# Third phase: where VectorE takes the score maxima of the next group's first stream

## What was changed

VectorE takes the maxima of the next group's stream 0 between the two streams' `add_out`, and those of stream 1 after both, where it took the two together. The programs of the other engines stay as they are.

```diff
                 add_out(0)
+                if following is not None:
+                    maxima(0, "s2", 0)
                 add_out(1)
                 dve.sem_inc(sem("x_done"), 1)
                 if following is not None:
-                    for u in streams:
-                        maxima(0, "s2", u)
+                    maxima(0, "s2", 1)
                 dve.wait_ge(sem("norm_rows_free"), g + (PRIMED + GROUPS))
                 for u in streams:
                     apply(u, 6, xrows, lambda t: NX[:, t, 0:D], "out_normed")
```

## The computation

```python
x = x + _L1_ffn_ref(...)                       # second phase: routed experts
x = x + _L2_xattn_ref(_layernorm(x), ctx_1024, mask_BxS2_bk0, ...)
x = x + _L2_ffn_ref(_layernorm(x), ...)
x = x + _L3_xattn_ref(_layernorm(x), ctx_1024, ...)
x = x + _L3_ffn_ref(_layernorm(x), ...)        # last phase: routed experts

def _L2_xattn_ref(query, key_value, key_mask, ...):
    Q = query @ Wq + bq; K = key_value @ Wk + bk; V = key_value @ Wv + bv
    scores = einsum('bqh,bkh->bqk', Q, K) / sqrt(hid)
    scores = where(key_mask[:, None, :], scores, -1e9)
    attn = softmax(scores, axis=-1)
    return einsum('bqk,bkh->bqh', attn, V) @ Wo + bo

def _L3_xattn_ref(inputs, context_sequence, ...):
    att = attention_head(inputs, inputs, inputs, ..., use_mask=True)
    norm = layer_norm(att + inputs, gamma, beta)
    att2 = attention_head(context_sequence, context_sequence, att, ..., use_mask=False)
    norm2 = layer_norm(att2 + norm, gamma, beta)
    ff = leaky_relu(norm2 @ W1 + b1, 0.2) @ W2 + b2
    return relu(layer_norm(ff + norm2, gamma, beta))
```

## Baseline

| what | value |
| --- | --- |
| median of 3 runs | 1595.13 us (1588.75 to 1598.43) |
| profiled execution, its own time | 1593.3 us |
| its span in the profile | 1591.5 us |
| mean granted TensorE clock | 0.888 of full |
| busy: TensorE matmul / VectorE / ScalarE / GpSimd | 1311.4 / 829.9 / 449.5 / 289.1 us |
| third phase in the trace | about 820 to 1150 us |
| turns from one group to the next | near 901, 986 and 1070 us |
| VectorE's maxima line in all (L2545) | 24 instructions, 424 ns each |

### One profiled run, no edit

One profiled execution on the slowest core, in us unless ns is written; L12 is line 12 of the kernel. 1 busy time (PEld: TensorE's weight loads), 2 busy tenths in 40 slices (PEclk: granted clock), 3 DMA queues, 4 the chain that ended last, 5 costly groups with the idle time before them and its releaser, 6 DMA issues.

```text
span 1591.5 us, 25724 instructions
## 1 busy us (share of the span) xinstructions
PE 1311.4 (82%) x8174; PEld 1072.9 (67%) x8186; DVE 829.9 (52%) x2347; ACT 449.5 (28%) x1130; POOL 289.1 (18%) x307
## 2 busy tenths in 40 slices
PE   5777587587559897898977878878699999999997
PEld 3554354354348676788855656656589999999996
DVE  2249868868876867212244757585752222222222
ACT  2635226226222333111233332323221111111111
POOL 2010012012020002000124244451521111111111
PEclk9887678678679999999988898988799999999999
DMA  9995032032066376888511001010478888888884
GB/s 338 353 294 134 0 106 103 0 108 100 0 238 215 111 282 236 292 283 290 196 32 40 14 27 54 27 40 1 182 252 303 327 313 306 323 313 305 325 316 146
DMA packets 116319, 291.53 MB, mean 183 GB/s; under 512 B 8192, under 2 KB 90528, under 8 KB 101024
## 3 DMA queue, kind: packets, MB, share of 16 engines
q1 hardware_dynamic: 106032, 273.00, 48.8%
q0 software_dynamic: 10224, 17.77, 4.4%
HBM read 218.84 MB, written 71.90 MB: 183 GB/s over the span
## 4 chain that ended last, share of the span: by engine, by line
PE 49%; issue 20%; DVE 14%; DMA 6%; POOL 6%; ACT 3%; SPq 2%; DVEq 0%; POOLq 0%; ACTq 0%
PE bank L847 45%; DMA work<-in_moe 4%; DVE work L2539 2%; POOL expert_rows_in L2922 2%; DVE stats L1802 2%; PE bank L946 1%; ACT work L1481 1%; DMA expert_rows_out<-att_rows 1%; POOL rstd L2887 1%; DVE x_stream L2539 1%; PE bank L1194 1%; PE bank L1153 1%; ACT norm_cols L1621 1%; DVE work L1796 1%; POOL work L2965 1%
## 5 line engine op out<-in xcount | busy, mean ns | idle before, releaser
L847 PE MATMUL bank<-norm_cols,work 128*128 128x128 f32 x3424 | 423.8, 278 | 24.9 <-DMA work<-in_moe 16.8
L847 PEld LDWEIGHTS bank<-norm_cols,work 128*128 128x128 f32 x3424 | 413.7, 194 | 39.6 <-issue 27.6
L1796 DVE TENSOR_TENSOR extra<-bank,span 128x256 f32<-128x256 f32 x202 | 85.2, 424 | 381.3 <-ACT span L1580 381.3
L847 PE MATMUL bank<-work,extra 128*128 128x256 f32 x808 | 208.4, 382 | 0.1
L1580 ACT ACTIVATE span<-bank 128x256 f32<-128x256 f32 x202 | 77.6, 384 | 438.2 <-PE bank L847 438.2
L847 PEld LDWEIGHTS bank<-work,extra 128*128 128x128 f32 x808 | 139.1, 192 | 11.3 <-issue 0.4
L3077 POOL DMA_INDIRECT out_x<-att_rows,slot_token x39 | 60.7, 1557 | 341.8 <-ACT att_rows L1590 287.5
L847 PE MATMUL bank<-norm_cols,weights 128*128 128x128 f32 (+2 forms) x480 | 102.1, 373 | 18.2 <-ACT norm_cols L1621 11.4
L2887 POOL TENSOR_TENSOR rstd<-var_eps,neg_half 128x4 f32<-128x4 f32 x18 | 18.3, 1018 | 503.3 <-DVE var_eps L1808 503.3
L847 PEld LDWEIGHTS bank<-norm_cols,weights 128*128 128x128 f32 x480 | 77.7, 220 | 36.9 <-ACT norm_cols L1621 16.7
L847 PE MATMUL bank<-weights,norm_cols 128*128 128x512 f32 (+1 forms) x192 | 83.9, 582 | 8.3 <-ACT norm_cols L1621 5.5
(11 more groups left out here) (362 smaller groups left out, 2004.3 us busy)
## 6 DMA issues: line engine op xcount, KB each, us to landing
work<-in_moe SPq DMA_DIRECT2D x38, 2048.0 KB, 8.2
work<-in_moe SPq DMA_DIRECT2D x70, 1024.0 KB, 9.4
expert_rows_in<-zero SPq DMA_DIRECT2D x3, 5590.0 KB, 47.1
expert_rows_in<-zero SPq DMA_DIRECT2D x3, 5504.0 KB, 36.1
expert_rows_out<-zero SPq DMA_DIRECT2D x3, 5504.0 KB, 22.5
work<-in_moe SPq DMA_DIRECT2D x31, 512.0 KB, 5.8
weights<-in_moe SPq DMA_DIRECT2D x8, 1024.0 KB, 5.4
att_cols<-expert_rows_in SPq DMA_DIRECT2D x39, 130.0 KB, 2.0
```

The lines of the kernel that those rows point to most:

```text
L847: return pe.matmul(o, l, r, start=a, stop=z)
L1796: return dve.tensor_tensor(o, a, b, op)
```

## Expected

No engine was full; a chain through all engines (maxima, exponentials, transposes, matmuls) set the pace in the third phase. Turns of 2.8, about 3.0 and some 3.5 us made about 9 us: 1586 us expected, between 1580 and 1594.

## Timing with the edit

The kernel now needs 0.68% less time.

| | before | after |
| --- | --- | --- |
| median (6 runs each) | 1595.03 us (1588.75 to 1598.43) | 1583.32 us (1579.61 to 1587.30) |
| ratio, 95% interval | | 0.9932, 0.9908 to 0.9957 |
| profiled execution: own time, span | 1593.3, 1591.5 us | 1583.31, 1581.5 us |

A forecast was written before the change was run, and what follows sets the result against it.

The forecast's parts named there:

- VectorE loses nothing: At a turn, stream 1's steps come 0.4 us later, but the one maximum behind them ends where the second ended before.
- the gain is less than TensorE's wait: First turn: ScalarE's copy, after stream 1's exponentials, moves only 902.70 to about 902.4 us; 2.8 of 3.5 us gained.
- The sum: Three turns from group to group give 2.8, about 3.0 and some 3.5 us, about 9 us in all.
- the third turn: Stream 0's weighted sum there ran at the lower clock, 1.83 against 1.03 us; some 3.5 us may come back.
- The way to the other side: TensorE's wait moves behind the projection, later matmuls run slow (1.83 for 1.03, 3.3 for 1.89 us): no gain, 1597 us.

## Afterwards

### Why the prediction was right, and which terms were off

**The main cause.** At each of three turns from one group of rows to the next, TensorE stood still for 3.5 to 4.4 us (a hole in its work) while VectorE worked on the second stream, and then ran a context projection at the lower clock (3.30 to 3.62 us for 8 matmuls) on the path. With the first stream's maximum taken earlier, ScalarE's exponentials start at once, the projection runs inside the hole in 1.89 us, and the way through each turn, from the statistics of the first stream's residual step to the moment when VectorE takes up its weighted sum, is 2.82, 3.00 and 3.97 us shorter, 9.79 in all; 10.8 us (6.9 to 14.7) were timed. When ScalarE was made to wait for both maxima, with VectorE's new order kept, the kernel took 1596.01 us, as before the change (ratio 1.0008).

**That VectorE loses nothing** held: at the first turn the last maximum ended 5.98 us after the statistics of the first stream's residual step before the change and 6.05 us after it. The first stream's scores ended at 897.99 us and its maximum began at 898.02, right behind the residual step's last statistic, so it hardly waited; it pushed the second stream's steps back by 0.41 us, which the missing second maximum gave back.

**That the gain is less than TensorE's wait**, because ScalarE copies the first transposed probabilities only behind the second stream's exponentials, held too. Counted from the same statistics, the transposes came 3.7 us earlier at the first turn, the copy 0.5 and the weighted sum 2.9; for the copy 0.3 and for the sum 2.8 had been forecast. The Trainium skill (PSUM — Partial Sum Buffer, section "Engine vs sequencer instructions") calls ScalarE's queue strictly first in, first out, and the trace agrees: the copy starts right behind the second stream's exponentials, at 903.49 us, four microseconds after the transposes began. With the copy put ahead of them, the way got shorter by another 1.00 us at two turns, and then VectorE, still busy, set the pace.

**The sum** was 2.8, 3.0 and 3.5 us, about 9; the turns gave 2.82, 3.00 and 3.97, and the timed difference was 10.8 us (6.9 to 14.7). The mis-sized term is the third turn, by 0.5 us: its weighted sum started 3.25 us earlier and took 0.73 us less itself. By the reckoning used for the first turn (the copy 0.3 us earlier, the sum 0.4 us behind it) the third turn's own rows would have given 3.07 us, and 3.9 with the 0.8 us of the clock, as the projection ahead of that sum was the slowest of the three (3.62 us).

**The clock's part.** The prediction counted the lower clock for the third turn's weighted sum alone, 0.8 us, and that sum did fall from 1.83 to 1.10 us. That the projection on the path was slow as well went into its sum only as a measured time. The runs show what that was worth in the old order: with two useless projections done in the hole and the real one left behind the transposes, the real one ran in 1.89 us at every turn, the ways became 6.15 us shorter and the kernel 0.52% faster, although TensorE did more work. With the projection only moved ahead of the transposes, the ways became 7.97 us shorter. These are not two shares of the 9.79 us, as both remedies act on the same slow projection. In the changed kernel that projection was done 2.3 us before the weighted sum began at the first turn; as an estimate, even at 3.62 us it would have ended at 903.39 us, ahead of the sum at 903.97. How the gain of the change divides between clock and order is therefore not shown; either remedy alone gave the larger part of it at the turns. The Trainium skill (TensorE: Matmul & The Clock Gate, section "What's actually happening") says that the clock has two levels and that the engine's recent activity decides between them; the trace agrees: the same 8 matmuls take 1.89 or up to 3.62 us, the longer time behind the hole.

**The way to the other side**, that TensorE's wait moves behind the projection and leaves the next matmuls slow, was half true. The wait did move there, 2.30, 2.72 and 2.46 us long, but the weighted sums behind it took 1.10 us each. With the maxima as before and the projection done ahead of the transposes, it did happen at one turn: the sum took 2.04 us and the next projection 3.62. That kernel still won 0.44% with no earlier maximum at all. The price set on this way did not add up either: 0.8 us for the sum and 1.4 for a projection make 2.2 us a turn and 6.6 at three, less than the 9 us that it was to take back.

**What stays open.** The times move by somewhat more than the sums of the turns in several kernels (10.8 against 9.8, 7.0 against 2.8), and part of that lies outside the turns. In the profiles of the seven kernels, one of each, the first turn begins between 892.6 and 900.9 us, though no edit acts ahead of it, and the stretch behind the last turn takes 510.4 to 517.7 us. In that stretch the router's 16 matmuls took 3.41 to 3.56 us in four kernels and 1.92 us in three, the changed one among these. Why the clock is up there in some and not in others is not shown.

### What to carry to other kernels

Where an engine with a fixed program waits for one stream's result while the engine that makes it works on the other, hand over the first result as soon as it is ready, and look at what then waits behind it in every queue: here the copy and then VectorE itself capped the gain. Price a hole in TensorE's work by its length and also by the work behind it: compare the same matmuls before and after the hole in the timeline. Independent work that stands behind the awaited matmuls can be moved ahead of them; that alone gave 7.0 us here (3.8 to 10.0), beside 10.8 for the change.

### What the runs showed of the hardware

Useless matmuls can pay: 16 more of them at each of three turns (3.62 us each time) made the kernel 8.3 us faster (5.1 to 11.6), 6.15 us of it at the turns, where the matmuls behind kept the higher clock. And the length of a stand alone did not tell whether the clock falls: behind stands of 2.63 and 2.40 us a projection ran in 3.35 and 3.31 us, while behind stands of 2.30, 2.72 and 2.46 us, after the change, the weighted sums kept the higher clock. With the projection ahead of the transposes, a stand of 2.75 us at the second turn left the weighted sum behind it at 1.10 us, and one of 2.39 us at the third was followed by a sum of 2.04 us.
